# Adding the causal mask of the diagonal score tiles with VectorE in place of TensorE, and a new placing of the row maxima

### Which function is being tuned?

```python
scores = jnp.einsum('bhqd,bhkd->bhqk', q, k) / math.sqrt(HEAD_DIM)
causal = jnp.tril(jnp.ones((seq_len, seq_len), dtype=bool))
scores = jnp.where(causal[None, None, :, :], scores, jnp.float32(-1e+20))
attn = jax.nn.softmax(scores, axis=-1)
out = jnp.einsum('bhqk,bhkd->bhqd', attn, v)
```

### What was edited?

In diagonal steps, TensorE no longer adds the mask to the scores with a matmul of the identity by the mask. VectorE adds it instead, in place in PSUM, once per half: 128 partitions by 4 heads by 128 columns. ScalarE waits for that addition. The units of the maxima are placed anew over the steps: 17 steps ahead in place of 18, and by weights of VectorE's work, 0.55 of a plain step's share in diagonal steps and correspondingly more in plain ones. VectorE's list follows TensorE's order within a step.

```diff
-LEAD, FIRST_LEAD = 18, 14
+LEAD, FIRST_LEAD = 17, 14
+DIAGONAL_ROOM = 0.55
@@ def max_entries():
-    entries = []
+    diagonal = lambda k: STEPS[(k - LEAD) % NS][0] == STEPS[(k - LEAD) % NS][1]
+    room = [DIAGONAL_ROOM if diagonal(k) else 1.0 for k in range(NS - 1)]
+    work = [(1.25 if u[2] == 3 else 1.05) if masked_late(u) else 1.0 for u in MAXES]
+    entries, k = [], 0
     for n in range(NM):
+        while k < NS - 2 and sum(work[:n]) * sum(room) >= sum(room[:k + 1]) * sum(work):
+            k += 1
         for c in range(QC - 1):
             if n == ends[c] + 1 + TURN_AFTER:
-                entries.append((n * (NS - 1) // NM, "turn", c))
-        entries.append((n * (NS - 1) // NM, "max", n))
+                entries.append((k, "turn", c))
+        entries.append((k, "max", n))
@@ part_b
-        mkq = masks[:, 1:2, :].broadcast_to([P, 2, P])
+        mkq = masks[:, 1:2, :].broadcast_to([P, GROUP, P])
@@ ScalarE, exps
-                act.wait_ge(st_ready, 2 * n + half + 1)
+                if i == c:
+                    act.wait_ge(st_masked, 2 * (g * QH + c) + half + 1)
+                else:
+                    act.wait_ge(st_ready, 2 * n + half + 1)
@@ VectorE
+            def mask_scores(g, s, half):
+                lo = half * P
+                at = st_ps[:, half, :, lo:lo + P]
+                dve.wait_ge(st_ready, 2 * (g * NS + s) + half + 1)
+                nc.vector.tensor_tensor(at, at, mkq, ALU.add).then_inc(st_masked, 1)
@@ VectorE, group
-                    for more, n in entries_in(s, first, last):
+                    entries = entries_in(s, first, last)
+                    ends, diagonal = min(2, len(entries) // 2), STEPS[s][0] == STEPS[s][1]
+                    for half, part in enumerate((entries[:ends], entries[ends:len(entries) - ends])):
+                        for more, n in part:
+                            take(g + more, n)
+                        if diagonal:
+                            mask_scores(g, s, half)
+                    for more, n in entries[len(entries) - ends:]:
                         take(g + more, n)
@@ TensorE, scores
-                                          stop=not diagonal)
-                    if diagonal:
-                        mm = nc.tensor.matmul(out[:, :, lo:lo + P], ident_m, mkq, start=False, stop=True)
+                                          stop=True)
```

More of the change, by code:

```diff
@@ L682, in part_b @@
         m_hi_done, m_rows = sem("m_hi_done"), sem("m_rows")
-        st_ready, exp_done = sem("st_ready"), sem("exp_done")
+        st_ready, st_masked, exp_done = sem("st_ready"), sem("st_masked"), sem("exp_done")
         sum_step, sum_done, batch_done = sem("sum_step"), sem("sum_done"), sem("batch_done")
```

### Where does the old version spend its time?

How to read it: one execution, slowest core, us unless ns; L and a number is a source line. 1 busy time by engine, 2 the same in 40 slices (tenths; PEclk the granted TensorE clock), 3 DMA queues, 4 the chain that set the end, 5 groups by cost and what they waited for, 6 DMA issues and landing times. The chain is left out here.

```text
span 3416.7 us, 59964 instructions
## 1 busy us (share of the span) xinstructions
PE 3284.0 (96%) x24336; PEld 2305.6 (67%) x24336; DVE 2268.4 (66%) x4106; ACT 1421.2 (42%) x1679; POOL 2240.1 (66%) x1033
## 2 busy tenths in 40 slices
PE   1999999999999999999999999999999899999999
PEld 1778888746666666666666666666665688888887
DVE  3667777677777777777777777777774444444443
ACT  2222223235565665655565555555556211001100
POOL 3443320159999999999999999999998223323331
PEclk9999999999999999999999999999999999999999
DMA  8999884651221122122122212212211343353332
GB/s 236 240 261 233 229 237 128 175 170 35 64 64 48 48 68 58 40 71 62 42 58 64 53 41 64 56 37 67 58 44 46 107 98 92 90 99 91 96 85 68
DMA packets 248271, 335.09 MB, mean 98 GB/s; under 512 B 64370, under 2 KB 153714, under 8 KB 247994
## 3 DMA queue, kind: packets, MB, share of 16 engines
q1 hardware_dynamic: 229562, 264.13, 28.8%
q0 software_dynamic: 18432, 67.12, 9.1%
HBM read 227.73 MB, written 101.71 MB: 96 GB/s over the span
## 5 line engine op out<-in xcount | busy, mean ns | idle before, releaser
L923 ACT ACTIVATE probs<-st_ps 128x1024 f32<-128x1024 f32 (+1 forms) x1152 | 1062.7, 974 | 726.6 <-PE st_ps L1075 554.9
L975 DVE TENSOR_REDUCE mpart<-mx_ps 128x1 f32<-128x512 f32 (+2 forms) x1728 | 1111.1, 685 | 328.7 <-PE mx_ps L1036 217.5
L1036 PE MATMUL mx_ps<-k_max,qs 96*128 96x512 f32 (+3 forms) x2560 | 804.3, 401 | 12.6 <-DMA qs<-q_lo_scratch 4.7
L1075 PE MATMUL st_ps<-qs,k_score 98*128 98x512 f32 (+1 forms) x2304 | 664.6, 399 | 0.9 <-issue 0.8
L893 POOL TENSOR_TENSOR sums<-probs 128x1024 f32<-128x1024 f32 x252 | 601.4, 2387 | 68.7 <-ACT probs L923 62.1
L895 POOL TENSOR_TENSOR sums<-sums,probs 128x1024 f32<-128x1024 f32 x252 | 604.7, 2400 | 20.4 <-ACT probs L923 0.5
L1036 PEld LDWEIGHTS mx_ps<-k_max,qs 96*128 96x128 f32 x2560 | 425.7, 191 | 266.7 <-DVE mpart L975 139.6
L1093 PE MATMUL od_ps<-probs,vs 128*32 128x256 f32 (+1 forms) x9216 | 590.9, 374 | 0.3 <-ACT od_sb L930 0.3
L901 POOL TENSOR_TENSOR sums<-sums,probs 128x1024 f32<-128x1024 f32 (+1 forms) x252 | 531.3, 2108 | 19.8
L1075 PEld LDWEIGHTS st_ps<-qs,k_score 98*128 98x128 f32 x2304 | 433.1, 191 | 86.5 <-issue 10.0
L1281 POOL TENSOR_TENSOR h<-h,bb 128x1024 f32<-128x1024 f32 x32 | 104.1, 3253 | 508.5 <-DVE xn_c L1355 508.5
(11 more groups left out here) (118 smaller groups left out, 4022.9 us busy)
## 6 DMA issues: line engine op xcount, KB each, us to landing
qs<-q_hi_scratch SPq DMA_DIRECT2D x128, 256.0 KB, 4.8
h_scratch<-hbuf SPq DMA_DIRECT2D x32, 512.0 KB, 9.1
q_hi_scratch<-rot_hi SPq DMA_DIRECT2D x64, 256.0 KB, 3.9
q_lo_scratch<-rot_lo SPq DMA_DIRECT2D x64, 256.0 KB, 4.7
qs<-q_lo_scratch SPq DMA_DIRECT2D x64, 256.0 KB, 5.9
o_scratch<-od_sb SPq DMA_DIRECT2D x128, 128.0 KB
o_in<-o_scratch SPq DMA_DIRECT2D x32, 512.0 KB, 5.0
o_in<-recip_scratch SPq DMA_DIRECT2D x128, 128.0 KB, 8.1
```

Of the source, the lines that this page charges most:

```text
L923: nc.scalar.activation(probs[:, n % SLOTS, half, :, lo:QW], st_ps[:, half, :, lo:QW], ACT.Exp, scale=float(HD) ** -0.5).then_inc(exp_done, 1)
L975: nc.vector.tensor_reduce(mpart[:, rows, kc], scored, AX, ALU.max).then_inc(max_done, 1)
L1036: mm = nc.tensor.matmul(out[:, j], qs[c][0:K_ROWS, h, t * P:(t + 1) * P], k_max[0:K_ROWS, kc * CT:kc * CT + w], start=j == 0, stop=late or ...
L1075: mm = nc.tensor.matmul(out[:, :, lo:QW], k_score[0:M_ROW + 2, kt * P:(kt + 1) * P], qs[c // 2][0:M_ROW + 2, h:h + 2, at + lo:at + QW], st ...
```

### How long did it take before?

| | before |
|---|---|
| device time, median of 3 (lowest to highest) | 3426.32 us (3425.76 to 3431.14) |
| the profiled execution's own time | 3418.53 us |
| its span | 3416.7 us |
| TensorE busy | 3284.0 us, 96% |
| VectorE busy | 2268.4 us, 66% |
| GpSimd busy | 2240.1 us, 66% |
| ScalarE busy | 1421.2 us, 42% |
| granted TensorE clock | 0.99 of full speed |

### Did it help?

Change in run time: -1.5%.

The changed kernel takes 3372.55 us (median of 4, 3371.2 to 3374.32), the kernel before, run beside it, 3426.04 us (median of 4). The ratio is 0.9848, with a 95% interval of 0.9835 to 0.986: 1.5% faster, some 53 us.

A forecast was written before the change was run, and what follows sets the result against it. The prediction took TensorE's stream to bound the attention, with GpSimd's idle time, about 95 us, capping any gain. Its sum was 3426 - 45 (masks off diagonal steps) + 15 (plain steps) = 3396 us, between 3355 and 3445.

The forecast's parts named there:

- TensorE's stream sets the pace in the attention, and mask matmuls removed from it shorten the kernel.: In the attention, TensorE is busy 239 of 240 us and ScalarE waits for scores; 512 mask matmuls leave TensorE.
- Each diagonal step saves 0.35 us, 45 us in all.: In 128 diagonal steps, first score to next unit falls from 1.13 us to 0.75 to 0.8, some 45 us.
- VectorE's additions take 684 ns each, 175 us in all, and the thinner diagonal steps hold them.: 256 mask additions on VectorE, busy about 209 us in 240; diagonal steps lose 1.0 us of work, gain 1.4.
- Plain steps give back 15 us.: Plain steps get about 4.5 units, 3.1 us of VectorE in some 3.3; more bank waits cost 15 us.
- The strongest way to the other side: exponentials delayed by the additions, 3467 us.: Diagonal halves' exponentials start 1 to 2 us later, losing 64 us there, 22 in plain steps; chance of slower 0.27.

### Why was the prediction right, and which of its steps missed?

The main cause: taking the 512 mask matmuls off TensorE shortens each of 128 diagonal steps by 0.5 us, 64 us in all, but only where neither VectorE nor a load holds those steps, and the new placement of the maxima (fewer in diagonal steps, 17 steps ahead in place of 18) clears both. With the masks alone moved the kernel took 3421.7 us against 3419.9 (ratio 1.0009), with the placement alone moved 3436.6 us (1.0049); together they give 0.9848. Neither half is a gain.

- *TensorE's stream sets the pace in the attention, and mask matmuls removed from it shorten the kernel.* Right, with this condition: leaving the masks out altogether saved 25 us under the old placement (ratio 0.9927 against 1) and 71 us under the new one (0.9840 against 1.0049).
- *Each diagonal step saves 0.35 us, 45 us in all.* Right in kind, too small: 0.50 us and 64 us. I took the distance from the first score's matmul to that of the next unit, 1.13 us, and guessed 0.75 to 0.8 us without masks. In matched steps of two kernels that distance was 1.12 us with and 0.70 without. Even so it hides a part: between the weight loads in front of these matmuls it was 1.32 and 0.82 us, and the whole step shortened by 0.52.
- *VectorE's additions take 684 ns each, 175 us in all, and the thinner diagonal steps hold them.* Right: they took 697 ns and 168 us, VectorE was busy 207 of 240 us where 209 was forecast, and leaving them out gained only 3 us. With four maxima left in diagonal steps, they used up all that the matmuls had given (ratio 1.0009 with them, 0.9927 without additions and mask matmuls).
- *Plain steps give back 15 us.* The sum came near by luck: with the placement alone moved the kernel took 17 us more (3436.6 against 3419.9). The working missed twice. Plain steps lengthened by far more, 3.95 us per group in that kernel and 3.07 (49 us in all) in the changed one. They took over 15 units per group, each of which takes TensorE's time too, and TensorE's weight loads for maxima waited 162 us for VectorE in place of 140. And the sum had no term for what the same units give back by leaving the diagonal steps: 2.56 us per group, 41 us in all. The two omissions nearly cancelled.
- *The lead of 17 in place of 18* had no term at all, and this was the most serious gap. The load of the next group's fourth query block starts behind the last scores of a group and takes about 6 us; at 18 steps ahead its first user stands in the third step. The slow diagonal steps of the kernel before hid nearly all of that (leaving the load out saved 7 us in the whole kernel). The faster ones run into it: the whole change at 18 steps ahead took 3439.3 us, slower than before, and 3377.4 us with that reload left out. At 17 steps ahead the trace shows no wait for it.
- *The strongest way to the other side: exponentials delayed by the additions, 3467 us.* It did not come about: 3 us. The real way to the other side was the load wait and the half clock behind it.

So 3396 us was forecast and 3372.6 measured, inside 3355 to 3445, with the right sign and a little over half of the gain. The gain came short because the mask term was too small: 71 us under the new placement against the 45 of the sum. Of these, 64 us lie in the diagonal steps, and some 10 in one plain step where a subtraction of VectorE ran longer with the masks on TensorE. The placement (17 us against 15) and the additions (3 us against nothing) change little.

In sum, all of the net gain sits in the first four of a group's 36 steps: they fell from 14.70 to 11.49 us, while the other 32 kept their 106.3 us. That is a balance and not the place where the masks act. In the other 32 steps the placement alone costs 3.22 us and moving the masks as well gives 3.19. In the first four both are gains, 1.83 and 1.38 us. Three of these four steps are diagonal; the old placement put 16 units of maxima and a transpose there and the new one 11 units, and the load is awaited there. Of the 1.83 us the load can hold at most about 0.7, what leaving it out of the kernel before gave in these steps (14.70 to 14.02); how the rest divides was not taken apart further.

### What carries over to other kernels?

Work moved from one engine to another is worth what the slowest of the others leaves: price it together with the schedule that makes room, since each half alone can measure as nothing or as a loss. When a stage gets shorter, list the loads that start at a fixed point near its beginning and find their first user, for a wait that was hidden before can cost more than the whole gain. Price a matmul that is removed by start-to-start distances of the weight loads, up to the next one behind the group, and not by its busy time: the 512 mask matmuls had some 145 us of that (284 ns each), gave 64 us in the diagonal steps where nothing else held these, and by matmul starts in one step would have shown 0.42 us where the step gained 0.52.

### What did the runs show of the hardware?

- A wait for a load (1.8 to 3.7 us in 15 groups) cost more than itself where TensorE's clock fell after it. Behind a wait of 2.1 us it ran at 1.2 GHz for 6.6 us, and the first four steps of that group took 17.44 us; in a group that waited 2.34 us at the full clock they took 14.61, and without the load 12.45. Over 15 groups the load cost 4.15 us each (16.60 against 12.45 us), 62 us in the kernel, of which 39.6 us are the idle time itself; that the other 22 or so are the clock is an estimate from these figures. Why two of the 15 waits left the clock alone stays open. The Trainium skill, "TensorE: Matmul & The Clock Gate", Part 1, describes the throttled level as the default that activity lifts, as the granted clock of 0.50 and then 1.00 shows here.
- Adding a bf16 mask in place to 128x512 f32 scores in PSUM takes VectorE 690 ns (682 to 733), as long as a maximum over as many elements (683 ns), with the operand repeated over four heads by its access pattern.
- VectorE's subtraction of two operands in SBUF (128x512, the low part of a weight) took anything from 0.68 to 2.76 us: a median of 1.02 us in the changed kernel, and 2.12 us with the new placement and the masks on TensorE. There the step around it lasted 4.55 us or more in eight groups, in place of about 3.27 in the other groups and in the kernel with the same placement and no masks, some 10 us in all. GpSimd's additions ran beside it; whether they stretch it was not tried.
